# Storing the heads' one-hot tiles in DRAM in a message-passing kernel

### What does this kernel compute?

```python
def _agg(entity_emb, relation_emb, head, tail, relation_type):
    head_emb = entity_emb[head]
    tail_emb = entity_emb[tail]
    rel_emb = relation_emb[relation_type]
    ricci = _l2_normalize(tail_emb + rel_emb)
    hyper_head = expmap0(head_emb)
    hyper_tail = expmap(tail_emb, hyper_head)
    hyper_rel = expmap(rel_emb, hyper_head)
    res = project(mobius_add(hyper_tail, hyper_rel))
    res = logmap(res, hyper_head) + ricci * 1e-07
    res = jax.nn.relu(res)
    sums = jnp.zeros((n_entities, res.shape[-1]), res.dtype).at[head].add(res)
    counts = jnp.zeros((n_entities,), res.dtype).at[head].add(1.0)
    return sums / jnp.clip(counts, 1.0, None)[:, None]
```

### Which lines change?

The second sort's `types` step on VectorE also makes the heads' one-hot tiles of each group, in two halves of 16 tiles, in scratch space; SyncE stores each half (128 x 2048 float32, 104 halves in all, 109 MB) in DRAM. Both hyperbolic passes load each half into `onehot` once TensorE has summed with its former content, and TensorE waits for that load and not for VectorE. The small tiles of the relation types (`type_hot`) are still made by VectorE.

```diff
+        head_hots = nc.dram_tensor("head_hots", (2 * GROUPS, P, HG * P), FP32, kind="Internal").ap()
...
+        hot_half = [flat_msg[:, 0:HG * P], flat_hot[:, 5900:5900 + HG * P]]
...
+            def store_hot(i, h, u):
+
+                await_reg(sp, "sp", types_made, 6 * i + (3 * h + u + 2))
+                sp.dma_start(head_hots[bass.ds(4 * i + (2 * h + u), 1)].rearrange("a q c -> (a q) c"), hot_half[u]).then_inc(hot_moved[h][u], 16)
+
+            def load_hot(m, i, h, u, free):
+                if free:
+
+                    await_reg(sp, "sp", scattered, 4 * i + (m * SUMMED + 2 * h + u - 3))
+                sp.dma_start(onehot[:, h, half(u), :].rearrange("p t n -> p (t n)"),
+                             head_hots[bass.ds(4 * i + (2 * h + u), 1)].rearrange("a q c -> (a q) c")).then_inc(hot_moved[h][u], 16)
+
             def types_pair(i, free):
                 for h in range(2):
                     if free:
-                        await_reg(sp, "sp", types_made, 2 * i + (h - 1))
+                        await_reg(sp, "sp", types_made, 6 * i + 3 * (h - 1))
                     load_pay(0, i, h)
+                for h in range(2):
+                    for u in range(2):
+                        store_hot(i, h, u)
                 for h in range(2):
                     store_rel(i, h)
...
                             await_reg(sp, "sp", S["mixed", m], MIXES * 2 * i + MIXES * (h - 1))
                             load_rel(i, h)
+                            for u in range(2):
+                                load_hot(m, i, h, u, True)
...
                 if q % (QG // 2) == 0:
-                    await_reg(pe, "pe", hot_made, 2 * g + (m * HOT + q // (QG // 2) + 1))
+                    await_reg(pe, "pe", hot_moved[h][q // (QG // 2)], 16 * i + ((m + 1) * LOADED + 16))
...
                 dve.drain().then_inc(types_made, 1)
+                for u in range(2):
+
+                    for k in range(2):
+                        if k < h or turned:
+                            await_reg(dve, "dve", hot_moved[k][u], 16 * i + (16 if k < h else 0))
+                    V.tensor_tensor(hot_half[u].rearrange("p (t n) -> p t n", n=P), over(pay[:, h, half(u), 1], P),
+                                    ps_sort_iota.unsqueeze(1).to_broadcast([P, HG, P]), ALU.is_equal)
+                    dve.drain().then_inc(types_made, 1)
...
                 t = half(u)
-                V.tensor_tensor(onehot[:, h, t, :], over(pay[:, h, t, 1], P),
-                                ps_iota.unsqueeze(1).to_broadcast([P, HG, P]), ALU.is_equal)
                 V.tensor_tensor(type_hot[:, h, t, :], over(pay[:, h, t, 2], R),
                                 ps_iota[:, 1:R + 1].unsqueeze(1).to_broadcast([P, HG, R]), ALU.is_equal)
                 dve.drain().then_inc(hot_made, 1)
```

More of the change, by code:

```diff
@@ L206, in build @@
         rel_moved = [sem(f"rel_moved_{h}") for h in range(2)]
+        hot_moved = [[sem(f"hot_moved_{h}_{u}") for u in range(2)] for h in range(2)]
+        transposed, sel_copied = sem("transposed"), sem("sel_copied")
+        TURNS = GROUPS * QG
         types_made, types_turned, types_kept, rel_made, rel_kept = (
@@ L213, in build @@
             if n < 2:
-                for m in ("transposed", "sel_copied", "fetched", "fetch_copied", "asked", "answered", "coefficients", "mixed"):
+                for m in ("fetched", "fetch_copied", "asked", "answered", "coefficients", "mixed"):
                     S[m, n] = sem(f"{m}_{n}")
@@ L322, in run_pass @@
                         load_rel(0, h)
+                        for u in range(2):
+                            load_hot(m, 0, h, u, False)
                 with sp.Fori(1 if m < 2 else 0, ITERS) as i:
@@ L354, in _ @@
                 sp.wait_ge(rel_moved[h], LOADED)
+                for u in range(2):
+                    sp.wait_ge(hot_moved[h][u], LOADED)
             meet(sp, BN["prep0"])
@@ L541, in types @@
             def types(i, h, first=False):
-                await_reg(pe, "pe", types_made, 2 * i + (h + 1))
+                await_reg(pe, "pe", types_made, 6 * i + (3 * h + 1))
                 if not first:
@@ L607, in _, with turn @@
             sum_regs = [pe.alloc_register(f"sum_block_{j}") for j in range(HG)]
-            def turn(m, g, h, q):
+            def turn(m, i, h, q):
+                g = 2 * i + h
                 if q % (QG // 2) == 0:
-                    await_reg(pe, "pe", hot_made, 2 * g + (m * HOT + q // (QG // 2) + 1))
+                    await_reg(pe, "pe", hot_moved[h][q // (QG // 2)], 16 * i + ((m + 1) * LOADED + 16))
                 if q > 1:
-                    await_reg(pe, "pe", S["sel_copied", m], g * QG + (q - 1))
+                    await_reg(pe, "pe", sel_copied, g * QG + (m * TURNS + q - 1))
                 for j in range(4):
                     last = nc.tensor.transpose(ps_sel[q % 2][:, j * P:j * P + P], onehot[:, h, 4 * q + j, :], ident[:, :])
-                last.then_inc(S["transposed", m], 1)
+                last.then_inc(transposed, 1)
             def fetch(m, g, h, q):
                 await_reg(pe, "pe", S["fetch_copied", m], g * QG + (q + 2))
-                await_reg(pe, "pe", S["sel_copied", m], g * QG + (q + 1))
+                await_reg(pe, "pe", sel_copied, g * QG + (m * TURNS + q + 1))
                 for j in range(4):
@@ L627, in fetch, with fetch_group @@
                 last.then_inc(S["fetched", m], 1)
-            def fetch_group(m, g, h):
-                turn(m, g, h, 0)
-                turn(m, g, h, 1)
+            def fetch_group(m, i, h):
+                g = 2 * i + h
+                turn(m, i, h, 0)
+                turn(m, i, h, 1)
                 for q in range(QG):
@@ L636, in fetch_group @@
                     if q + 2 < QG:
-                        turn(m, g, h, q + 2)
+                        turn(m, i, h, q + 2)
             def sum_group(m, g, h):
@@ L672, in run_pass @@
                     with pe.Fori(0, ITERS - 1) as i:
-                        fetch_group(m, 2 * i + 1, 1)
+                        fetch_group(m, i, 1)
                         sum_group(m, 2 * i, 0)
-                        fetch_group(m, 2 * i + 2, 0)
+                        fetch_group(m, i + 1, 0)
                         sum_group(m, 2 * i + 1, 1)
-                    fetch_group(m, GROUPS - 1, 1)
+                    fetch_group(m, ITERS - 1, 1)
                     sum_group(m, GROUPS - 2, 0)
@@ L814, in copy_sel @@
                     def copy_sel(q):
-                        await_reg(act, "act", S["transposed", m], g * QG + (q + 1))
-                        nc.scalar.copy(sel_t[:, q % 2, :], ps_sel[q % 2][:, :]).then_inc(S["sel_copied", m], 1)
+                        await_reg(act, "act", transposed, g * QG + (m * TURNS + q + 1))
+                        nc.scalar.copy(sel_t[:, q % 2, :], ps_sel[q % 2][:, :]).then_inc(sel_copied, 1)
                     def copy_fetch(q):
```

### Where does the old version spend its time?

One profiled execution on the slowest core, in us unless ns is written; L12 is line 12 of the kernel. 1 busy time (PEld: TensorE's weight loads), 2 busy tenths in 40 slices (PEclk: granted clock), 3 DMA queues, 4 the chain that ended last, 5 costly groups with the idle time before them and its releaser, 6 DMA issues. The chain is left out here.

```text
span 24637.4 us, 207525 instructions
## 1 busy us (share of the span) xinstructions
PE 12188.6 (49%) x52285; PEld 10180.9 (41%) x52286; DVE 9559.8 (39%) x15381; ACT 2026.5 (8%) x3737; POOL 16804.4 (68%) x16828
## 2 busy tenths in 40 slices
PE   3223434677766777577773345343434334334443
PEld 1111222566655666466673335333333323333332
DVE  6555444788867888711111111211111121111112
ACT  0000001222222222200010001000000000000000
POOL 4777777777756777577736773677477757774776
PEclk5555566555555555555555555555555555555555
DMA  0000001222222222211111111111211121121112
GB/s 23 2 2 12 25 24 51 49 51 52 51 34 57 51 52 52 46 27 27 27 11 30 28 28 13 28 28 28 21 28 28 28 27 28 28 27 22 28 28 27
DMA packets 756117, 757.00 MB, mean 31 GB/s; under 512 B 442264, under 2 KB 522332, under 8 KB 735826
## 3 DMA queue, kind: packets, MB, share of 16 engines
q0 software_dynamic: 528384, 505.04, 13.2%
q1 hardware_dynamic: 227410, 248.99, 3.2%
HBM read 650.94 MB, written 102.11 MB: 31 GB/s over the span
## 5 line engine op out<-in xcount | busy, mean ns | idle before, releaser
L439 POOL DMA_INDIRECT rows<-table_lin,pay x9984 | 9419.2, 943 | 4773.4 <-issue 3000.7
L1424 DVE TENSOR_TENSOR acc<-acc,pair 128x1024 f32 x832 | 1016.1, 1221 | 10663.1 <-PE pair L661 10525.0
L661 PE MATMUL pair<-rows,onehot 128*128 128x64 f32 x19968 | 4800.1, 426 | 0.0
L661 PEld LDWEIGHTS pair<-rows,onehot 128*128 128x128 f32 x19968 | 4493.1, 332 | 520.7 <-issue 520.7
L649 PE MATMUL pair<-ones_bf,zeros_bf 1*128 1x512 bf16 x1664 | 837.8, 604 | 7625.5 <-issue 7594.4
L439 POOL DMA_INDIRECT rows<-table_hyp,pay x3328 | 3438.0, 1033 | 1319.7 <-issue 1019.8
L649 PEld LDWEIGHTS pair<-ones_bf,zeros_bf 1*128 1x128 bf16 x1664 | 109.2, 99 | 7753.3 <-issue 7753.3
L625 PE MATMUL pair<-tab,sel_t 128*128 x6656 | 1677.1, 434 | 1286.8 <-ACT head L822 447.4
L625 PEld LDWEIGHTS pair<-tab,sel_t 128*128 128x128 f32 x6656 | 1475.8, 327 | 1599.2 <-issue 1599.2
L423 POOL DMA_INDIRECT payload_src<-rows x1600 | 1556.0, 972 | 738.1 <-issue 738.1
L423 POOL DMA_INDIRECT payload_dst<-rows x1600 | 1560.4, 975 | 493.8 <-issue 486.9
(11 more groups left out here) (299 smaller groups left out, 15326.5 us busy)
## 6 DMA issues: line engine op xcount, KB each, us to landing
rows<-table_lin,pay POOLq DMA_INDIRECT x9984, 2.4
rel<-rel_rows SPq DMA_DIRECT2D x52, 1056.0 KB, 5.5
xs<-rel_rows SPq DMA_DIRECT2D x52, 1056.0 KB, 4.9
rows<-table_hyp,pay POOLq DMA_INDIRECT x3328, 2.5
rel_rows<-rel SPq DMA_DIRECT2D x26, 1056.0 KB, 4.1
rel_rows<-xs SPq DMA_DIRECT2D x26, 1056.0 KB, 4.2
payload_src<-rows POOLq DMA_INDIRECT x1600, 2.1
payload_dst<-rows POOLq DMA_INDIRECT x1600
```

What stands on the lines that cost most here:

```text
L439: pool.indirect_dma_start(out=rows[:, h, t, 0:width], out_offset=None, in_=table[:, :], in_offset=bass.IndirectOffsetOnAxis(ap=pay[:, h, t ...
L661: last = nc.tensor.matmul(sums[:, bass.ds(at, D)], onehot[:, h, t, :], mv, start=False, stop=False, skip_group_check=True)
L1424: V.tensor_tensor(flat_acc[:, at], flat_acc[:, at], ps_half[u], ALU.add)
```

### How fast was the old version?

| What | Value |
|---|---|
| Time, median of 3 | 24631.85 us (24630.52 to 24632.59) |
| Profiled execution, its own time | 24639.28 us |
| Profiled execution, span | 24637.4 us |
| TensorE matmul busy | 12188.6 us, 49% |
| VectorE (DVE) busy | 9559.8 us, 39% |
| ScalarE (ACT) busy | 2026.5 us, 8% |
| GpSimd (POOL) busy | 16804.4 us, 68% |
| Moved by DMA | 757.00 MB, mean 31 GB/s |

### Faster or slower?

New time over old: 0.9894, so faster.

The changed kernel takes 24372.8 us (24367.2 to 24376.4), the kernel before beside it 24632.2 us: 0.9894 of it, 95% interval 0.9877 to 0.9911, so 259 us faster. The forecast was 24310 us, range 24220 to 24470.

The account below looks back on a forecast made before the run. The prediction took a per-group cycle of GpSimd and VectorE to bound the hyperbolic passes: 24632 us, less 350 us over 104 groups, plus 30 us for the sort's start and stores, gives about 24310 us, range 24220 to 24470.

Parts of the forecast that it names:

- GpSimd would become the sole bound: Hyperbolic passes: with two VectorE instructions of 2.28 us gone per group, GpSimd alone sets the period, 51.2 us.
- The size of the period: Hyperbolic passes, each group: 42.8 us of gathers, 8.0 of mixing, some 0.4 of semaphores; 51.2 us, 3.4 us less.
- the term of GpSimd's mix: GpSimd's three mixing instructions in each group of the hyperbolic passes: 3.63 + 2 x 2.17 = 8.0 us of work.
- The gathers' term: GpSimd's 32 gathers in each hyperbolic group: 1.033 us each with 0.306 us of issue between them, 42.8 us.
- about 1 us of VectorE's 4.6 would be idle: Hyperbolic passes, each group: VectorE reaches the mix about 4.6 us earlier, and about 1 us of that becomes idle time.
- the second sort would cost 30 us: Second sort: the added one-hot halves fit VectorE's waits, except 30 us for the sort's start and stores that hold VectorE.
- The way to be slower: Hyperbolic passes: 2 MB loaded per group lengthens each of 3328 gathers by 0.2 us, 666 us, about 24980 us; slower 0.07.

### Why was the prediction right on the sign and close on the size?

**The cause of the gain.** VectorE's chain of a group set the time in which GpSimd could do its mix, and the change took 4.6 us out of that chain. From 5000 to 7000 us of the kernel before, GpSimd waited 107 us for VectorE inside its mixes, and VectorE never for GpSimd. When VectorE made both halves of the tiles again in the hyperbolic passes, into scratch space, while TensorE went on using the loaded ones, the kernel took 0.9999 (0.9990 to 1.0009) of the time before, in place of the changed kernel's 0.9894. So the gain of 259 us comes from VectorE's work; the tiles' earlier arrival gives nothing by itself. That the loads cost nothing measurable in the changed kernel itself was shown by a run with 15 of 16 parts of them left out, told below.

**That GpSimd would become the sole bound: right.** It stood in the timeline of before: GpSimd went from its last gather straight into the mix and lost its time only inside it (1.30 and 1.59 us of waiting for VectorE) and behind it. After the change those waits are gone, and leaving out another 1.36 us of VectorE's work in each group (the relation-type tiles) gave 0.9899 (0.9883 to 0.9916), no better.

**The size of the period: the term of GpSimd's mix was too small.** The prediction took GpSimd's new round as 42.8 us of gathers, 8.0 us of mixing and 0.4 us of semaphores, 51.2 us, 3.4 us less than a period of 54.6. Measured are 42.7 us and 9.1 us, 51.8 us, from a period of 54.4 us as a mean of both passes. The gathers' term was right. The step that was too small is the mix: its three instructions were summed from their durations in the kernel before, 3.63 us and twice 2.17. There GpSimd started the second of them only after VectorE's first half mix had ended. Now it starts 0.34 us after the first, while VectorE's second half mix (two SBUF inputs), which the first had held, still runs for 0.8 us, and it takes 2.77 us in place of 2.18; the third takes 2.20 us as before. In the trace of every kernel measured here it takes 2.8 us where that overlap is there and 2.2 us where it isn't. That is 0.6 of the 0.7 us by which 9.1 exceeds 8.0 + 0.4. The gain is 2.58 us in each of 102 periods, 263 us, in place of 350: about 65 us of the difference is the new round, 0.64 us too short, and about 18 us is the old one, put at 54.6 where the mean was 54.42.

**That about 1 us of VectorE's 4.6 would be idle: too simple.** The prediction treated VectorE's saving as something that GpSimd gets back microsecond for microsecond up to its own bound. It doesn't. With only 2.29 us of work put back the kernel took 0.9986 (0.9976 to 0.9996) of the time before: nearly nine tenths of the gain was gone. VectorE's first half mix ends in an instruction of 1.23 us that reads two tiles in SBUF. Where it starts 1.4 us or more ahead of GpSimd's first mixing instruction (3.63 us, SBUF to SBUF), it takes 1.23 us. If it starts beside it, or 0.2 us ahead, it is held until GpSimd's has ended, and took 4.38 us (4.9 us from 0.2 us ahead). In the changed kernel it starts 2.1 us ahead of the mix; 2.29 us more of work put it just behind. Making GpSimd start its mix after that instruction, with half of the work back, brought 0.9986 to 0.9951 (0.9935 to 0.9968): nearly four tenths of what was lost (0.35 of 0.92 percentage points) is this collision. The rest fits VectorE's own round, which is then 53.4 us long with GpSimd waiting 1.8 us for it in each group; no run takes that part by itself. In the kernel before the same late start gave 1.0003 (0.9993 to 1.0013), since there VectorE's round of 54.6 us is the bound in any case. So the length of VectorE's round set the time before, GpSimd's sets it after, and the collision makes the way from one bound to the other steeper than the work itself.

**The shared port.** The Trainium skill's page "SBUF — State Buffer", section "Who interferes with whom", says that VectorE and GpSimd share one pair of SBUF ports, and that a VectorE instruction with two SBUF inputs contends with a GpSimd instruction that reads SBUF while one with at most one SBUF input does not, unless it runs in one of VectorE's 2-port modes. The traces agree on the products: the instruction with two SBUF inputs goes from 1.23 to 2.81 and 4.38 us beside GpSimd's, and the one ahead of it, with one input in PSUM, stays at 1.22 us while GpSimd's mixing runs beside it at its usual 2.18 us.

**That the second sort would cost 30 us: wrong, it costs nothing.** The prediction read rightly that VectorE waits 14.3 us in each half step there, and then added 30 us for the start and for stores that hold VectorE. The first gather of the passes starts 0.1 us later than before; the stores held VectorE for under 4 us in 1400, in idle time that it had.

**The way to be slower, that the loads' traffic lengthens the gathers: it didn't happen.** The gathers went from 1033 to 1037 ns. With 15 of 16 parts of each load left out the kernel took 0.9888 (0.9871 to 0.9904) of the time before, as with all of it.

The two errors in size, 87 us too much gain in the passes and 30 us too much cost in the sort, partly cancel.

### What carries over to other kernels?

When two engines alternate, work out the round of each by itself, and for each instruction ask what will run beside it after the change: GpSimd's second mixing instruction was 0.6 us longer than measured before, because it now starts while a VectorE instruction that it collides with still runs. Taking work from the longer round pays until the other's is reached; where the two hold each other up, the way there can be steep, so a cut of half the size may bring nearly nothing (0.14% here, where the whole brought 1.06%). Constant tiles that an engine makes in every pass can be loaded from DRAM instead where that engine is the bound and DMA has room (it was busy 23% of the passes before): 2 MB more in each group of 52 us cost nothing here.

### What did the runs show of the hardware that was not expected?

- A VectorE instruction with two SBUF inputs that starts after GpSimd's does not slow down in part. In all of these traces it ends 1.1 us after the end of GpSimd's first mixing instruction, wherever it started between 0.2 us ahead of it and 2.7 us behind its start: 2.81 us when it came 1.91 us after the mix's start, 4.38 us when it came 0.35 us after.
- Small copies, with one SBUF input, are held too. In one of the two groups of a loop turn, VectorE's third instruction, a copy of 32 elements per partition from `rows`, took 0.17 us in the kernel before and 2.17 us in the changed one, beside GpSimd's last mixing instruction (`DVE L1281` at 6058.93, under L480 from 6056.09 on). It ended 0.04 us after GpSimd's. In the kernel before, the first copy of such a group was held instead: 1.69 us, ending 0.05 us after GpSimd's last mixing instruction.

```profile
6042.24 1.69 DVE L1242 COPY sc<-rows 128x32 f32<-128x32 f32 x1 [0.73 <-issue]
```

```profile
6058.93 2.17 DVE L1281 COPY sc<-rows 128x32 f32<-128x32 f32 x1
```

- It also goes the other way. A gather that GpSimd issued 0.25 us after VectorE's product of two SBUF tiles had started (6044.49, 2.29 us) took 2.90 us in place of 0.94, the last row of the timeline shown ahead of the prediction. It ended 0.86 us after the product had. One that ran beside a comparison with one input in PSUM (6000.60, 2.28 us) took 0.94 us. In the changed kernel it is the last gather before the mix that pays for VectorE's first half mix: issued at 6050.52 beside the instruction that ends at 6051.29, it took 1.58 us and ended 0.81 us after it.
- A wait added to GpSimd made a kernel faster by 0.35% and left another as it was.
